# Decoder kernel on 8 cores: q and k kept in DRAM as long rows of the contraction, the first weights loaded from ACT's queue, and the written-out order redrawn

## The chip, the cores and the metric

The kernel runs on all 8 cores of one Trainium2 chip. Each core takes 8 of the 64 sequences and runs the same program; the cores do not talk to each other. The metric is the device time of the slowest core in microseconds, as a median of runs.

## The reference, cut to what matters

A decoder of six sublayers on `x` of 64 sequences x 128 tokens x 128 features, with a context of 120 tokens per sequence. The one that the change touches is the second, a cross attention with 16 heads of 8 features:

```python
x = x + _L0_attn_ref(_layernorm(x), ...)              # state space by FFT, gated
x = x + _L0_xattn_ref(_layernorm(x), ctx, ctx, mask, ...)
x = x + _L0_ffn_ref(_layernorm(x), ...)
x = x + _L1_attn_ref(_layernorm(x), ...)
x = x + _L1_xattn_ref(_layernorm(x), ctx, ...)        # linear attention
x = x + _L1_ffn_ref(_layernorm(x), ...)               # FP4 weights and activations

def _L0_xattn_ref(q, k, v, mask, w_q, b_q, ...):
    Q = split_heads(q @ w_q.T + b_q)                  # 16 heads of 8
    K = split_heads(k @ w_k.T + b_k)
    V = split_heads(v @ w_v.T + b_v)
    scores = einsum('bhqd,bhkd->bhqk', Q, K) / sqrt(8)
    scores = where(mask == 0, -1e9, scores)
    out = einsum('bhqk,bhkd->bhqd', softmax(scores), V)
```

## The kernel before, in words

**Work.** A core's 8 sequences are handled in 4 groups of two (g = 0 to 3), so most steps exist four times; `keys` works on halves of four sequences (i = 0, 1). A step such as `peaks.213` is group 2, sequence 1, fourth quarter of the heads.

**Order.** Nothing is scheduled at run time. `ORDER` (L70) is a text with one list of steps for each engine: TensorE ("tensor"), VectorE ("vector"), ScalarE ("scalar"), GpSimd ("gpsimd") and the queue of SyncE ("sync", which issues nearly all DMAs). `run` calls the steps in that order; each waits on semaphores for what it needs. The number after `@` in TensorE's list is the PSUM bank that the step takes. A step in front that waits therefore holds up all that stand behind it on its engine.

**Scores in six terms.** q and k are float32, the score matmuls are bf16. So each is split into three bf16 parts (high, mid, low): `query_high` (ScalarE, L1274), `query_left` (GpSimd, L1472), `query_mid` (ScalarE, L1278), `query_low` (GpSimd, L1476), and the same for keys (L1263, L1264, L1464, L1268, L1468). Six products of parts make up a score; a pair of heads contracts over 2 x 8 features x 6 terms = 96 rows (`PR`). The features lie on the partitions in another order than the contraction wants, so q and k go through DRAM: `store_keys` and `store_queries` (L1536, L1557) write the parts, some of them two or three times, and `place_keys` and `place_queries` (L1549, L1565) read them back into `k6` and `q6`, one row of the contraction on each partition.

The DRAM tensors before are `s_q [128 features, 6 terms, sequences]` and `s_k` alike. A row of the contraction on one partition holds 8 pairs of heads, and these lie far apart in DRAM: each piece that is read at once is 256 bf16, 512 bytes. A group's q is 384 KB in one DMA of 768 such pieces; a half of the keys is four DMAs of 192 KB.

**The stretch around the change.** `stats1`, `moments1`, `rstd1`, `shift1`, `apply1` (layer norm of group g after `add0`), `turn1`, `xT1`, `queries`, `query_bias`, then the parts, the stores, the placing. `peaks` (TensorE L622, L626) computes the scores once for each row's maximum, which VectorE takes (L1001), 32 times in all; `shifts`, `turn_shifts`, `shift_copy`, `store_shifts` and `place_shifts` put the negative maximum as four more rows under q; `scores` (L645, L649) computes the scores again, transposed and shifted, `exps` (L1302) follows, then `weigh` (L664), `turn_raw`, `turn_on` and `project` (L690), which ends the sublayer of a group. The ones under k that pick the shift of each head are made on VectorE (`head_ones`) and put there by a DMA from ScalarE's queue (`place_ones`, L1320), 128 KB into 4 partitions.

**Filling.** TensorE's list puts other work between: `values` (L604), `kv_rows` (L771) and `kv_sums` (L780) of the later linear attention. VectorE's list puts `table_step` (the FP4 rounding of the last sublayer's weights, 27 steps) between the peaks. `turn_weight` and `place_weight` (L815, L1370) turn these weights on TensorE and copy them on ScalarE; `gate_up.00` (L826) waits for all nine.

**Loads.** SyncE's list issues ctx, states, x in four parts, split, keys, mask, first, rows, early, gu_high, late. `all_first` holds the identity and the transform of the first sublayer.

## Time and profile before

| | us |
|---|---|
| three runs | 175.06, 175.57, 174.29 (median 175.06) |
| profiled execution | 174.95 |
| span of its slowest core (core 4) | 173.2 |
| spans of the 8 cores | 166.3 to 173.2 |
| busy PE / DVE / ACT / POOL | 138.1 / 124.3 / 121.4 / 80.1 |
| DMA | 14584 packets, 10.83 MB |

The span runs from the first to the last instruction of a core; 1.75 us of the profiled execution's time lie outside it. Busy time is an average over the whole span: no engine is busy all the time, and which one holds the others up changes from stage to stage. So the stages are read one by one.

### The profile page before, as it was taken

What the parts mean: (1) busy time and instruction counts of PE and PEld (TensorE: products, weight loads), DVE (VectorE), ACT (ScalarE), POOL (GpSimd) and SP (SyncE); (2) the same over time, 40 slices, a digit from 0 to 9 for tenths busy, and PEclk for the clock granted to TensorE, in tenths of its full rate; (3) what the DMA queues carried; (4) which work ended last, traced back from release to release, by engine and by line L of the source; (5) the groups of instructions that cost most, each with busy time, mean ns of one, the idle gap of its engine ahead of it and who ended that gap; (6) DMA issues with size and microseconds to landing.
All of it is one profiled execution on the core that took longest, in us unless ns stands there. A gap on an engine that the chain in (4) does not pass through costs nothing.

```text
span 173.2 us, 3356 instructions; the slowest of 8 cores (166.3 to 173.2 us)
## 1 busy us (share of the span) xinstructions
PE 138.1 (80%) x1078; PEld 98.0 (57%) x1078; DVE 124.3 (72%) x406; ACT 121.4 (70%) x309; POOL 80.1 (46%) x125
## 2 busy tenths in 40 slices
PE   0098998894929999999999979698886467984973
PEld 0037887662717666777687643586764243553763
DVE  0763999742935997986562863686899978899780
ACT  8737576886433274488999799988976397868551
POOL 8234796999200300013011163404365768899900
PEclk9999999999996999999999999999999969999699
DMA  3898328068589150000000000000000000000011
GB/s 119 150 277 325 87 74 170 13 199 237 147 187 146 35 149 16 4 9 6 6 0 4 2 0 4 0 0 0 6 0 0 0 0 0 0 2 2 30 34 62
DMA packets 14584, 10.83 MB, mean 63 GB/s; under 512 B 1605, under 2 KB 13670, under 8 KB 14566
## 3 DMA queue, kind: packets, MB, share of 16 engines
q1 hardware_dynamic: 14434, 10.48, 23.7%
q10 hardware_dynamic: 132, 0.13, 0.6%
q8 instruction: 9, 0.15, 0.4%
q14 instruction: 9, 0.07, 0.2%
HBM read 6.74 MB, written 3.74 MB: 60 GB/s over the span
## 4 chain that ended last, share of the span: by engine, by line
PE 46%; DVE 17%; ACT 17%; DMA 8%; issue 7%; POOL 2%; SPq 1%; DVEq 0%; POOLq 0%
PE bank L664 5%; PE bank L645 4%; PE bank L649 4%; PE bank L522 4%; DMA all_keys<-in_all_keys 3%; DVE nm L1001 3%; DMA q<-s_q 3%; ACT xn L280 3%; DVE wide L975 3%; PE bank L622 3%; PE bank L846 3%; PE bank L626 2%; PE bank L594 2%; PE bank L505 2%; PE bank L826 2%
## 5 line engine op out<-in xcount | busy, mean ns | idle before, releaser
L270 POOL TENSOR_TENSOR n_rs<-n_mv,neg_half 128x2 f32<-128x2 f32 x28 | 20.0, 719 | 57.6 <-DVE n_mv L265 56.3
L1001 DVE TENSOR_REDUCE nm<-bank 128x4 f32<-128x480 f32 x32 | 19.3, 650 | 8.6 <-PE bank L626 8.6
L280 ACT ACTIVATE xn<-x,n_nb,n_rs 128x128 f32<-128x128 f32 x40 | 17.5, 492 | 7.3 <-DVE n_nb L274 7.3
L1302 ACT ACTIVATE probs<-bank 120x512 f32<-120x512 f32 x32 | 16.7, 614 | 6.5 <-PE bank L649 6.2
L622 PE MATMUL bank<-pen,identb 128*128 128x480 bf16 x32 | 12.3, 383 | 5.9 <-issue 3.2
L826 PE MATMUL bank<-guT,xT 128*128 128x352 f32 x32 | 12.3, 527 | 4.8 <-ACT dnT L1370 3.3
L957 DVE TENSOR_TENSOR x<-bank,x 128x256 f32<-128x256 f32 x12 | 5.0, 420 | 12.6 <-PE bank L690 7.0
L257 DVE BATCH_NORM_STATS2 n_st<-x 128x6 f32<-128x128 f32 x48 | 11.4, 279 | 2.8 <-DMA x<-in_x 2.5
L649 PE MATMUL bank<-q,k 100*128 100x128 bf16 x128 | 12.4, 218 | 0.0
L626 PE MATMUL bank<-k,q 96*128 96x240 bf16 x64 | 12.3, 274 | 0.0
L645 PE MATMUL bank<-penT,identb 128*128 128x512 bf16 x32 | 12.2, 381 | 0.1
L649 PEld LDWEIGHTS bank<-q,k 100*128 100x128 bf16 x128 | 9.9, 97 | 3.9
L826 PEld LDWEIGHTS bank<-guT,xT 128*128 128x128 f32 x32 | 6.6, 220 | 9.0 <-issue 4.7
L1221 ACT COPY xT<-bank 128x256 f32<-128x256 f32 x24 | 8.6, 368 | 3.8 <-PE bank L505 3.6
L1455 POOL TENSOR_TENSOR x<-x,all_rows 128x256 f32<-128x256 f32 x12 | 9.2, 784 | 4.1 <-ACT xn L280 2.1
L522 PE MATMUL bank<-xT,all_late 128*128 128x256 f32 x24 | 7.5, 402 | 2.9 <-ACT xT L1221 2.8
L846 PE MATMUL bank<-dnT,hT 128*128 128x128 f32 (+1 forms) x48 | 7.3, 299 | 2.5 <-ACT hT L1386 2.5
L505 PE MATMUL bank<-all_first,xn 128*128 128x128 f32 x40 | 8.1, 286 | 1.4 <-ACT xn L280 1.2
L594 PE MATMUL bank<-all_keys 128*128 128x512 f32 x2 | 2.1, 1142 | 8.8 <-DMA all_keys<-in_all_keys 8.8
L626 PEld LDWEIGHTS bank<-k,q 96*128 96x128 bf16 x64 | 6.5, 101 | 4.0 <-issue 0.6
L664 PE MATMUL bank<-probs,vbd 120*32 120x128 f32 x256 | 8.6, 276 | 0.0
L846 PEld LDWEIGHTS bank<-dnT,hT 128*128 128x128 f32 (+1 forms) x48 | 6.5, 209 | 3.2 <-issue 2.3
(235 smaller groups left out, 410.5 us busy)
## 6 DMA issues: line engine op xcount, KB each, us to landing
k<-s_k SPq DMA_DIRECT2D x8, 192.0 KB, 6.5
q<-s_q SPq DMA_DIRECT2D x4, 384.0 KB, 6.1
all_late<-in_all_late SPq DMA_DIRECT2D x1, 883.0 KB, 10.1
s_k<-k SPq DMA_DIRECT2D x2, 384.0 KB, 5.0
s_q<-q SPq DMA_DIRECT2D x4, 192.0 KB, 3.2
x<-in_x SPq DMA_DIRECT2D x4, 128.0 KB, 4.5
s_k<-k SPq DMA_DIRECT2D x2, 256.0 KB, 4.9
s_q<-q SPq DMA_DIRECT2D x4, 128.0 KB, 2.9
```

The costliest lines, as they stand in the source:

```text
L270: pool.tensor_tensor(self.rs[:, g, :], self.mv[:, g, :, 1], self.half[:], ALU.pow).then_inc(self.rstd_ready, 1)
L280: last = act.activation(out[:, b, :], x[:, b, :], ACT.Identity, bias=self.nb[:, g, b:b + 1], scale=self.rs[:, g, b:b + 1])
L522: columns.mark(pe.matmul(out[:, 0:W], weight, value, start=True, stop=True), what, g)
L622: pe.matmul(out[:, 0:4 * LC].rearrange("p (h k) -> p h k", h=4), identb[:], pen[:].unsqueeze(1).broadcast_to([P, 4, LC]), start=True, stop ...
L626: last = pe.matmul(out[:, 2 * t * LC:2 * (t + 1) * LC].rearrange("p (h k) -> p h k", h=2), q6[0:PR, g, pair, b * L:(b + 1) * L], k6[0:PR, ...
L645: pe.matmul(out[:].rearrange("p (h q) -> p h q", h=4), identb[:], penT[:].unsqueeze(1).broadcast_to([P, 4, P]), start=True, stop=False)
L649: last = pe.matmul(out[:, at:at + P], k6[0:NR, g, h // 2, h % 2, b * P:(b + 1) * P], q6[0:NR, g, h // 2, b * L:(b + 1) * L], start=False, ...
L664: last = pe.matmul(out[32 * t:32 * t + 32, half_ * P:(half_ + 1) * P], vbd[:, j, 32 * h:32 * h + 32], probs[:, j % 2, h, :], start=(two_ = ...
L826: pe.matmul(out[:, 0:IN], xT[:, g, b * P:(b + 1) * P], guT[:, i, :], start=True, stop=True).then_inc(gu_made, 1)
L846: last = pe.matmul(out[:, b * P:(b + 1) * P], hT[0:n, j % 2, f, :], dnT[0:n, f, :], start=(f == 0), stop=(f == 2))
L1001: dve.tensor_reduce(nm[:, g, b, :, 2 * i:2 * i + 2].rearrange("p j s -> p s j"), banks.of["peak", u][:, 0:4 * LC].rearrange("p (s j k) -> ...
L1302: act.activation(probs[:, j % 2, 4 * i:4 * i + 4, :].rearrange("p h q -> p (h q)"), banks.of["score", u][0:LC, :], ACT.Exp, scale=float(HD ...
```

## The change

**DRAM layout.** The columns of the query and key weights (and their biases) are permuted on the host, so that a partition of q or k is (feature within the pair, pair). The DRAM tensors become one row of the contraction each: `s_q [group, 96, 8 pairs x 256]` and `s_k [half, 96, 8 pairs x 512]`. A row is read back whole: 4096 bytes for q, 8192 bytes for k. `k6` is laid out by halves (i, head of the pair, pair, 512) to take such rows.

**DMAs.** Storing a half of the keys takes 5 DMAs (3 before), storing a group of queries 5 (3 before). Queries now repeat their high part three times, their mid part twice and store the low part once, so the last of the stores is 64 KB (192 KB before). `place_queries` of a group is three DMAs of 32 rows, of which two wait for the high and mid parts only. `place_keys` of a half is two DMAs of 48 rows (four before). `place_shifts` is one (two before), `place_parts` one (three before). `head_ones` and `place_ones` go; `load_ones` on SyncE's list loads the same 128 KB from a new input, between `store_keys.02` and `place_keys.0`.

**Loads.** `load_first` is issued by ScalarE on its own queue, behind `decays`. SyncE's list issues x.0 and split ahead of states; gu_high comes behind `store_queries.02`, gu_low behind `store_queries.20`.

**Order.** All five lists are redrawn. The parts that matter here, after:

```
tensor: ... spectra.0@0 spectra.1@2 turn0.0@3 ... inverse.1@3 any_rows@2 finals.0@0 gates.2@5 gates.3@6
  inverse.2@0 inverse.3@3 mixes.1@6 turn1.0@5 mixes.2@0 queries.0@6 mixes.3@2 finals.1@0 pen_turn@6
  finals.2@3 finals.3@6 kv_rows.0@0 kv_rows.1@6 kv_rows.2@1 turn1.1@3 turn1.2@2 queries.1@5 queries.2@2
  kv_rows.3@3 peaks.000@2 peaks.001@5 peaks.002@4 values.0@7 ... values.1@6 values.2@4 values.3@0
  turn_shifts.0@6 kv_sums.0@5 kv_sums.1@6 queries.3@2 peaks.100@1 ... peaks.112@4 scores.000@0 ...
  scores.013@5 weigh.00@1 turn_shifts.1@0 weigh.01@5 peaks.200@0 ...
vector: ... gating.0 y_cos.3 add0.0 stats1.0 moments1.0 split_biases.0 shift1.0 split_biases.1
  split_biases.2 split_biases.3 gating.1 any_copy split_biases.4 query_bias.0 gating.2 add0.1 pen_copy
  stats1.1 gating.3 moments1.1 add0.2 add0.3 stats1.2 stats1.3 moments1.2 shift1.1 moments1.3 shift1.2 ...
gpsimd: ... y_sin.2 bias0.0 bias0.1 bias0.2 bias0.3 y_sin.3 rstd1.0 query_left.0 query_low.0 rstd1.1 ...
  value_zeros.4 value_zeros.5 value_zeros.6 query_left.1 query_left.2 query_low.1 key_low.1 ...
sync: ... store_keys.02 load_ones place_keys.0 place_parts store_queries.00 store_queries.01
  store_queries.02 load_gu_high place_queries.00 place_queries.01 store_keys.10 store_keys.11
  store_queries.10 store_queries.11 store_queries.12 store_keys.12 place_queries.10 place_queries.11
  store_shifts.0 store_queries.20 load_gu_low place_shifts.0 store_queries.21 store_queries.22
  place_keys.1 place_queries.20 place_queries.21 ...
```

The same stretch before (TensorE): `queries.0 gates.3 values.0 values.1 turn1.1 turn1.2 pen_turn queries.1 queries.2 kv_rows.0 .. kv_rows.2 finals.3 kv_rows.3 peaks.000`, then all 24 peaks up to `peaks.213` ahead of `scores.000`; VectorE: `gating.0 split_biases.2 add0.0 split_biases.3 stats1.0`, and `shift1.1` ahead of `add0.3`; SyncE: `place_queries.0` behind `store_keys.10` and `store_queries.10`, `place_queries.1 place_queries.2 place_keys.1` in a row. `place_weight.0` to `.8` moves behind `apply5.0` on ScalarE.

The diff, cut to its core:

```diff
-    q_dram = nc.dram_tensor("s_q", [P, TERMS, B * L], BF16).ap()
-    k_dram = nc.dram_tensor("s_k", [P, TERMS, B * P], BF16).ap()
-    n_dram = nc.dram_tensor("s_n", [B, 2, 2, PAIRS, L], BF16).ap()
+    q_dram = nc.dram_tensor("s_q", [G, PR, PAIRS * W], BF16).ap()
+    k_dram = nc.dram_tensor("s_k", [2, PR, PAIRS * H2], BF16).ap()
+    n_dram = nc.dram_tensor("s_n", [G, 4, PAIRS * W], BF16).ap()
...
-    k6 = sb("k6", [P, G, PAIRS, 2, W], BF16)
+    k6 = sb("k6", [P, 2, 2, PAIRS, H2], BF16)
...
+            def load_ones():
+                sp.dma_start(k6[PR:NR].rearrange("p i j s w -> p i (j s w)").bitcast(F32),
+                             A["heads"].unsqueeze(1).broadcast_to([4, 2, PAIRS * H2])).then_inc(ones_placed, 16)
...
             def store_keys(i, n):
...
-                at, m = (0, 3, 5)[n], 3 - n
-                sp.dma_start(k_dram[:, at:at + m, i * H2:(i + 1) * H2],
-                             k3[:, i, n].unsqueeze(1).broadcast_to([P, m, H2])).then_inc(k_stored, 16)
+                if n == 0:
+                    sp.dma_start(k_dram[i, 5 * HD:7 * HD].rearrange("r (s w) -> (r s) w", w=H2),
+                                 k3[:, i, 0]).then_inc(k_stored[0], 16)
+                    return
+                for j in range(2):
+                    at, m = ((3, 0)[n - 1], (7, 9)[n - 1])[j] * HD, n + 1
+                    sp.dma_start(k_dram[i, at:at + m * HD].rearrange("(t d) (s w) -> (d s) t w", t=m, w=H2),
+                                 k3[j * P // 2:(j + 1) * P // 2, i, 0:m]).then_inc(k_stored[n], 16)
...
             def place_keys(i):
...
+                for j in range(2):
+                    mine = slice(j * PR // 2, (j + 1) * PR // 2)
+                    sp.dma_start(k6[mine, i, j].rearrange("r s w -> r (s w)"), k_dram[i, mine]).then_inc(k_placed, 16)
...
+            def place_queries(g, n):
+                if n == 0:
+                    sp.wait_ge(q_stored[0], 32 * (g + 1))
+                sp.wait_ge(q_stored[1], 32 * (g + 1))
+                if n == 1:
+                    sp.wait_ge(q_stored[2], 16 * (g + 1))
...
+                for at in ((0, 8 * HD), (4 * HD,))[n]:
+                    mine = slice(at, at + 4 * HD)
+                    sp.dma_start(q6[mine, g].rearrange("r s w -> r (s w)"), q_dram[g, mine]).then_inc(q_placed[g % 2], 16)
...
+    by_dim = np.arange(D).reshape(PAIRS, 2 * HD).T.reshape(-1)
...
+        "wqT": t("L0_xattn_w_q")[:, by_dim], "wkT": t("L0_xattn_w_k")[:, by_dim], ...
```

## Rows read from the trace of the kernel before

**Rows 1.** Stage table: us, busy of PE, PEld, DVE, ACT, POOL, clock, DMA share, GB/s.

```profile
30.80:42.90 12.10, 8.85 (x50) 6.58 (x51) 6.06 (x17) 9.83 (x25) 11.57 (x26) 1.00 0.52 147
48.00:51.30 3.30, 0.06 (x1) 0.03 (x1) 1.24 (x3) 1.10 (x5) 0.00 (x0) 1.00 0.87 195
51.30:55.10 3.80, 3.79 (x16) 2.75 (x17) 1.23 (x4) 1.04 (x4) 0.00 (x0) 0.55 1.20 180
60.90:98.50 37.60, 37.46 (x523) 27.38 (x524) 27.00 (x89) 29.34 (x70) 4.14 (x5) 1.00 0.08 21
```

**Rows 2.** Waits: engine, line, releaser: us in total, times, longest.

```profile
PE bank L622 <- DMA q<-s_q: 2.6, 1, 2.6
...
PE bank L826 <- ACT dnT L1370: 3.3, 1, 3.3
```

**Rows 3.** Line of TensorE's first `scores` matmuls, cores 4 and 7, and core 7's span.

```profile
L645 PE MATMUL bank<-penT,identb x32: 376/381/389, 60.9 to 90.8; 128*128 128x512 bf16 x32
...
L645 PE MATMUL bank<-penT,identb x32: 376/381/389, 54.5 to 84.3; 128*128 128x512 bf16 x32
...
core 7: 166.3 us, clock 0.967
```

**Rows 4.** Chain of waits: start, us, what.

```profile
14.97 0.43 PE bank L581 x2
...
24.17 1.26 DVE b_part L1058
...
25.75 0.67 DVE all_split L1060
...
34.80 2.34 DMA s_q<-q
37.16 5.48 DMA q<-s_q
...
43.46 0.20 PE bank L622
43.66 0.21 PE bank L626 x2
43.87 0.45 PE bank L604 x4
...
48.06 3.25 issue
```

**Rows 5.** SyncE's queue in order of time: start, time to issue, DMAs.

```profile
33.70 1.57 SPq L1557 DMA_DIRECT2D s_q<-q  x3
...
44.46 1.61 SPq L1565 DMA_DIRECT2D q<-s_q  x2
46.12 4.30 SPq L1549 DMA_DIRECT2D k<-s_k  x4
```

**Rows 6.** DMA in short stretches (last two numbers: share of engines, GB/s).

```profile
15.00:16.00 1.00, 1.00 (x4) 0.87 (x4) 0.00 (x0) 0.99 (x3) 0.76 (x1) 1.00 0.97 386
20.00:20.50 0.50, 0.50 (x7) 0.50 (x6) 0.50 (x3) 0.01 (x1) 0.50 (x1) 1.00 0.22 25
27.00:28.00 1.00, 0.60 (x6) 0.47 (x5) 1.00 (x5) 0.71 (x3) 0.81 (x2) 1.00 1.02 170
```

**Rows 7.** DMA landings: 64 KB stores of q; all DMAs of s_k; all of s_q.

```profile
s_q<-q SPq DMA_DIRECT2D x4, 64.0 KB, 2.5
DMA to landing us min/median/max: 3.3/4.9/8.6
DMA to landing us min/median/max: 1.7/3.7/7.8
```

**Rows 8.** Page, residual adds of VectorE: xcount | busy, mean ns | idle before.

```profile
L957 DVE TENSOR_TENSOR x<-bank,x 128x256 f32<-128x256 f32 x12 | 5.0, 420 | 12.6 <-PE bank L690 7.0
```

**Rows 9.** VectorE in order of time: `add0.3`; nine peaks.

```profile
39.27 0.42 DVE L957 TENSOR_TENSOR x<-bank,x 128x256 f32<-128x256 f32 x1 [1.69 <-PE bank L514]
...
55.77 5.16 DVE L1001 TENSOR_REDUCE nm<-bank 128x4 f32<-128x480 f32 x9
```

349 lines of the change are left out of this document (174 added, 175 removed).

## The prediction

> **What bounds the kernel now.** I read the profile in this order. First the table of stages [rows 1]. From 60.9 to 98.5 us TensorE works 37.46 of 37.60 us at a clock share of 1.00: this stretch is TensorE's, and no transfer matters in it (DMA share 0.08). From 30.8 to 42.9 it works 8.85 of 12.10, and from 48.0 to 51.3 nearly not at all, with no other engine busy either, only the DMAs (0.87). In the stretch behind, 51.3 to 55.1, it is busy again, but with the granted clock at 0.55, so mostly at 1.2 GHz, the lower level.
>
> Then the waits and the chain that ended last [rows 2, 4]: the queries of group 0 are stored (2.34 us) and read back (5.48 us), and TensorE stands idle 2.6 us for them ahead of the first peak, at 42.89. The second hole, 3.25 us up to 51.30, is named "issue"; in TensorE's list the next step there is `peaks.100`, which waits for nothing but q of group 1, and SyncE issued that DMA at 44.46 [rows 5]. So its landing took 6.84 us.
>
> Then the same points on the other cores [rows 3]. The first `scores` start at 60.9 us on core 4 and at 54.5 on core 7; the spans are 173.2 and 166.3. From the first scores to the end that is 112.3 and 111.8 us. What a core loses ahead of the scores it carries to its end almost unchanged, and it wins nothing back: the time is made before 61 us, and a microsecond gained there is one gained in the result.
>
> **The change part by part.** The profiled execution took 174.95 us, 0.1 under the median of 175.06; the sum is made against it.
>
> *Long rows.* Reading q and k back with 512-byte pieces keeps the DMA engines full (share 1.02) at 170 GB/s, while weight rows of some kilobytes ran at 386 GB/s with a share of 0.97 [rows 6]. The new rows are 4 and 8 KB. The price of a placing lies between these: 384 KB takes 2.2 us at the old rate and 1.0 at the other. I take 1.2, nearer to the weights since the pieces are like theirs, and about 2 us of latency beside it (the shortest placing of 192 KB landed after 3.3 us [rows 7]). The Trainium skill, "DMA: Bandwidth & Descriptors", Specifications, says that transfers reach line rate from 512 B on. By that the placings would stay as they are; the row speaks against it, and the case where it holds is a rival below.
>
> *The stores.* The last store of a group shrinks from 192 to 64 KB, which lands after 2.5 us [rows 7] against 2.34 now: worth nothing. The two more DMAs in each group and half cost SyncE about 0.5 us each (three take 1.57 [rows 5]). That is counted in the times below. ScalarE's DMA of the ones and VectorE's two small steps for them go; they lie beside other work at 13 to 16 us, worth nothing.
>
> *Ones.* 128 KB into 4 partitions run at 25 GB/s with a share of 0.22, some 4 of 16 engines, and thus about 5 us [rows 6]. Now they stand in SyncE's queue ahead of the first keys. Issued near 21.5, they end near 29, and these engines' share of the keys near 31. The first peaks come at 39: the cover is 8 us, cost nothing.
>
> *Group 0.* Here the order gains. `any_rows` no longer stands ahead of `spectra.0` (0.43). Two bias splits that stood ahead of the first residual add and of its statistics move back (1.26 and 0.67) [rows 4]; `y_cos.3` and a wait for `finals.0` take about 0.5 of that. Against this, GpSimd now has all of `bias0` and `y_sin.3` before `rstd1.0`; worked through, it starts near 25.9, so it is not late. Together 0.43 + 1.26 + 0.67 - 0.5 = 1.9 us. The low store is then issued at 34.8 - 1.9 = 32.9 and landed at 35.4; the last placing DMA goes out near 36.3 (high and mid need not wait for low) and lands 3.3 us later, at 39.6. No other store stands between, only gu_high, whose 256 KB are through by 37. First peak: 39.6 against 42.89.
>
> *Up to group 1.* TensorE then has 8 peaks of 0.41 us (0.20 + 0.21 [rows 4]), 3.3 us, and filler, of which four `values` at 0.45, `kv_sums`, a turn, `queries.3` and `turn_shifts.0` make some 4.1: it reaches `peaks.100` at 47.0. Group 1's q has a longer way than before: VectorE's list puts eleven short steps of about 0.4 us (a residual add is 0.42 [rows 8]) ahead of `shift1.1`. From the query bias at 30.2 that gives 34.8, then `apply1.1`, the turn, `queries.1`, high at 39.1, mid at 40.3, low at 41.2. Its mid stores are issued by 41.1 and landed at 43.5, the placing is out by 44.6 and lands at 48.0. So TensorE stands idle once, for 1.0 us, and `peaks.100` starts at 48.0 against 51.30: 3.3 us. By then `queries.3`, one `kv_sums` and `turn_shifts.0` are done, which come later before: 0.45 + 0.45 + 0.2 = 1.1 us more.
>
> *The clock.* A hole of 3.25 us was followed by 3.8 us at a share of 0.55 [rows 1]; the hole of 2.6 us before it [rows 2] was followed by none. With holes of 1 us I expect none, which is worth 3.8 x 0.45 = 1.7 us.
>
> *What comes next.* `scores.000` to `.013` now stand ahead of group 2's peaks. By 57.2 us TensorE has done 16 peaks, 8 scores and 2 weighs, where before it had 24 peaks at 60.7: in equal work the lead is 3.3 + 1.1 + 1.7 = 6.1 us. Group 2's q and the second keys (384 and 768 KB) are issued from 49.3 to 52.4, land near 56, and are needed at 57.2: hidden, by 1.2 us.
>
> *VectorE.* It then owes 8 peaks at 0.57 (5.16 us for nine [rows 9]), 4.6 us, less the table steps that filled its holes, about 2.2. It has 37.6 - 27.0 = 10.6 us of slack in the stretch that TensorE bounds [rows 1], but little of it early. Between 0 and 2.4 us come back; I take 0.5, near the lower end because of the slack.
>
> *Start and end.* `load_first` on ScalarE's queue is issued at about the same time as before (5 us) and was not what `taps_spectrum` waited for; x.2 and x.3 share the engines with its 256 KB. Cost between 0 and 0.8 us, taken as 0, as those bytes flow in either order. Nine weight copies leave ScalarE's busy stretch for an idle one, and `gate_up.00` no longer waits 3.3 us for the last of them [rows 2]; but behind it ScalarE's own steps up to the first silu hold the end, so I take 0, and 1.5 as the best.
>
> Sum: 174.95 - 6.1 + 0.5 = 169.4 us.
>
> **The rivals.**
>
> *Long rows buy nothing* (12%). The pieces stay at the old rate, or the DMA cuts the rows up again, so that the change does not do what it says. For: a read of DRAM just written may be slow whatever its rows are. Against: rows 6. Both placings are 1.0 us later, the two holes share that: 170.4 us.
>
> *VectorE becomes the bound* (12%). The whole 2.4 us of debt comes back: 171.3 us.
>
> *Group 2 is late* (12%). Keys and q stand in one queue. With the longest landing of q, 7.8 us [rows 7], from 52.4, `peaks.200` starts at 60.2 and not 57.2: 3.0 us, and 1.7 for the clock: 174.1 us. Four key placings took 4.30 us to issue [rows 5], which speaks for it; only two with long rows speak against it.
>
> *Group 1 is late* (8%), the case that ends slower. `shift1.1` now stands behind `add0.3`, which ended last time at 39.7 [rows 9]. I have it at 33.3, since group 3's gate and mix are moved forward. If it stays where it was, all of group 1 is 6.3 us later, `peaks.100` is at 54.3, and a hole of 7 us brings the low clock: 169.4 + 6.3 + 1.7 = 177.4 us. It decides from 3.9 us on, where the gain is under 1%.
>
> *The end gains too* (6%): 167.9 us, from the copies moved out of ScalarE's busy stretch.
>
> The forecast itself gets 50%.
>
> **How the numbers follow.** The likeliest is 169.4. Range: down to 166.6, the last rival with 1.3 less from a mild start; up to 174.3, which takes in all but the slower case. About 1% (1.75 us) is what a measurement of this kernel can tell from no change. Under 173.3 lie the forecast, the first two rivals, the last and a little of the third: 0.77. Within 1%: most of the third and half-way cases of the fourth, 0.14. Slower: 0.09.
>
> **What would show it.** Right, if in the changed kernel the first peak starts near 39.6 and `peaks.100` near 48 on the slowest core, the placings read at over 250 GB/s, the clock stays at 1.00 from 40 to 60 us, and the way from the first scores to the end, allowing for their earlier place in the order, loses nothing. Wrong, if a hole of 3 us or more stands ahead of `peaks.100` or `peaks.200`, if `shift1.1` comes past 38 us, or if VectorE is full from 57 to 80 us with TensorE waiting for banks.

## The result and the profile after

The changed kernel takes 180.31 us (median of 6 runs, 179.44 to 181.93), the kernel before 174.68 us beside it (6 runs, 173.7 to 175.57). The ratio is 1.033, with a 95% interval of 1.025 to 1.040: 3.3% slower, where a gain of 5.6 us was forecast. In some executions the cores of one die run some per cent longer at a lower granted clock; the ratios leave these out, the medians do not, and the profiled executions of `f2_old_rows_mended` (cores 4 to 7) and `f3_one_placing` (cores 0 to 3) are of this kind.

The profiled execution took 180.25 us. First the spans, from the first to the last instruction of a core, and the granted TensorE clock of each:

```profile
core 0: 174.6 us, clock 0.961
core 1: 178.5 us, clock 0.952
core 2: 168.8 us, clock 0.980
...
core 7: 171.9 us, clock 0.960
```

Cores 2 and 7 are no slower than the cores before (166.3 to 173.2 us). Something costs only some cores. The waits of core 1, the slowest, name it:

```profile
DVE pen L930 <- DMA all_first<-in_all_first: 6.1, 1, 6.1
...
PE bank L541 <- DMA all_first<-in_all_first: 4.7, 1, 4.7
...
PE bank L627 <- DMA q<-s_q: 3.2, 2, 2.9
```

The first two rows are new: before, no core shows a wait for `all_first`, which `taps_spectrum` (L541) needs. The third answers to [rows 2], at another place. The stage table of core 1 shows where (us, busy of PE, PEld, DVE, ACT, POOL, clock, DMA share, GB/s), as in [rows 1]:

```profile
44.50:52.90 8.40, 7.43 (x54) 5.60 (x55) 6.17 (x14) 6.60 (x21) 5.44 (x17) 1.00 0.71 170
...
62.30:65.30 3.00, 0.08 (x5) 0.07 (x2) 0.43 (x1) 0.37 (x1) 0.00 (x0) 1.00 0.93 223
65.30:72.00 6.70, 6.70 (x44) 4.43 (x45) 5.13 (x10) 0.71 (x2) 0.00 (x0) 0.75 0.22 66
```

The hole of 3.3 us ahead of `peaks.100` is down to 0.65, and a hole of 3 us with full DMA engines stands ahead of `peaks.200`. (The slowest core before showed the first hole at its largest: in the mean of the eight cores it was 1.6 us and is now 0.7, while the hole ahead of `peaks.200` went from 0.7 to 2.3.) The stretch at a low clock that followed the old hole (0.55 for 3.8 us) follows the new one (0.75 for 6.7 us), and costs as much: 6.7 x 0.25 = 1.7 us. The end is longer too. TensorE's `gate_up` of the last sublayer, before and after:

```profile
L826 PE MATMUL bank<-guT,xT 128*128 128x352 f32 x32 | 12.3, 527 | 4.8 <-ACT dnT L1370 3.3 <-ACT xT L1221 1.5
```
```profile
L833 PE MATMUL bank<-guT,xT 128*128 128x352 f32 x32 | 14.8, 618 | 3.6 <-ACT xT L1228 3.5
```

The same 32 matmuls take 2.5 us more, since more of them run at the lower clock.

One slow core says little where eight differ by 10 us. So all runs below are read in one table, with four stretches averaged over the eight cores of the profiled execution: from the start to VectorE's first product (`products.0`), from there to the first `peaks` matmul, on to the last of the 32 `scores` blocks, and from that to the end. The last number is the mean span.

```
                          start  to first   to last   to end   mean
                                  peaks      scores            span
before                     16.3    25.2       46.1      82.3   169.9
after                      18.7    23.6       48.6      83.8   174.7

e1_first_sp                16.6    23.9       49.1      84.1   173.7
e2_before_first_act        16.0    25.1       46.4      82.6   170.1
e3_first_act_at_once       16.2    23.4       49.1      84.1   172.8
e11_states_second          15.4    23.8       48.9      84.1   172.2

e4_rows_in_old_order       16.0    24.8       49.6      82.1   172.3
e9_new_order_old_rows      16.3    24.5       46.7      84.2   171.7
e5_short_pieces            15.9    24.2       50.0      84.0   174.1

e7_old_tail                16.0    23.6       49.1      82.2   170.9
e12_turn_first             15.8    23.6       49.8      84.7   174.0
e8_gpsimd_tail             15.5    23.9       49.6      96.0   185.0

e6_keys_early              16.5    23.6       54.9      85.0   179.9
f1_all_mended              15.9    24.0       49.3      81.8   171.0
f2_old_rows_mended         15.8    25.0       49.3      82.6   172.8
f4_keys_by_act             16.0    24.0       50.2      82.2   172.3
f3_one_placing             15.8    23.7       48.1      82.2   169.9
f5_both                    16.2    23.7       48.9      82.1   170.9

g1_before_start_mended     15.8    25.7       46.5      83.3   171.2
g2_same_first_act          15.5    25.7       46.5      82.8   170.6
```

The change costs 2.4 us at the start, gains 1.6 up to the first peaks, loses 2.5 on the way to the last scores and 1.5 behind them: 4.8 us of mean span. Three losses, and so three questions.

### The profile page after: what moved, and what is told of

It reads as the page before. It is cut to its first block, busy times and chain, and to the rows that moved or that the text cites. A ratio compares the mean times of both kernels' runs of the same rounds, so it can differ in the third digit from the quotient of the medians.

```text
span 178.5 us, 3389 instructions; the slowest of 8 cores (168.8 to 178.5 us)
## 1 busy us (share of the span) xinstructions
PE 138.4 (78%) x1078; PEld 99.0 (55%) x1078; DVE 127.9 (72%) x404; ACT 121.8 (68%) x309; POOL 79.5 (45%) x125
## 2 busy tenths in 40 slices
DMA packets 8806, 10.83 MB, mean 61 GB/s; under 512 B 1496, under 2 KB 7292, under 8 KB 8588
## 4 chain that ended last, share of the span: by engine, by line
PE 41%; DMA 16%; ACT 14%; DVE 14%; issue 5%; SPq 5%; POOL 4%; DVEq 0%
DMA all_first<-in_all_first 7%; DMA q<-s_q 5%; PE bank L527 4%; PE bank L671 3%; PE bank L853 3%; PE bank L656 3%; PE bank L651 3%; PE bank L627 3%; PE bank L557 3%; DVE nm L1002 3%; PE bank L631 2%; PE bank L833 2%; DMA all_states<-in_all_states 2%; ACT xn L286 2%; POOL k L323 2%
## 5 line engine op out<-in xcount | busy, mean ns | idle before, releaser
L833 PE MATMUL bank<-guT,xT 128*128 128x352 f32 x32 | 14.8, 618 | 3.6 <-ACT xT L1228 3.5
L627 PE MATMUL bank<-pen,identb 128*128 128x480 bf16 x32 | 12.8, 400 | 3.9 <-DMA q<-s_q 3.2
L631 PE MATMUL bank<-k,q 96*128 96x240 bf16 x64 | 12.8, 284 | 0.0
L833 PEld LDWEIGHTS bank<-guT,xT 128*128 128x128 f32 x32 | 7.6, 252 | 9.0 <-issue 7.2
L656 PE MATMUL bank<-q,k 100*128 100x128 bf16 x128 | 12.4, 218 | 0.0
L510 PE MATMUL bank<-all_first,xn 128*128 128x128 f32 x40 | 7.5, 280 | 2.0 <-ACT xn L286 1.5
L337 DVE SCALAR_TENSOR_TENSOR k<-k,q 128x352 f32<-128x352 f32 (+1 forms) x12 | 7.9, 668 | 0.2 <-ACT q L333 0.2
L323 POOL TENSOR_TENSOR k<-k,qh_rs 128x352 f32<-128x352 f32 x8 | 7.1, 899 | 1.5 <-DVE qh_sc L314 1.4
```

Of the source, the lines that this page charges most:

```text
L627: pe.matmul(out[:, 0:4 * LC].rearrange("p (h k) -> p h k", h=4), identb[:], pen[:].unsqueeze(1).broadcast_to([P, 4, LC]), start=True, stop ...
L631: last = pe.matmul(out[:, 2 * t * LC:2 * (t + 1) * LC].rearrange("p (h k) -> p h k", h=2), q6[0:PR, g, pair, b * L:(b + 1) * L], k6[0:PR, ...
L656: last = pe.matmul(out[:, at:at + P], k6[0:NR, g // KB, h % 2, h // 2, keys_at:keys_at + P], q6[0:NR, g, h // 2, b * L:(b + 1) * L], start ...
L833: pe.matmul(out[:, 0:IN], xT[:, g, b * P:(b + 1) * P], guT[:, i, :], start=True, stop=True).then_inc(gu_made, 1)
```

## The start: why `all_first` is late

Four kernels. Two of them move one word in the lists:

```diff
 e1:  "sync":   ... load_x.2 load_x.3
+               load_first load_rows load_early load_late ...
 e1:  "scalar": ... decays
-               load_first
 e2:  the kernel before, with the opposite move
```

> The changed kernel with one thing undone: load_first is again SyncE's tenth DMA, behind load_x.3, in the one queue with all other loads. Theory (the start was lost because all_first comes late when its load is issued by ScalarE on its own queue): the wait of taps_spectrum for all_first (4.7 us on the slowest core of the changed kernel) is gone, the first products start near 17.2 us instead of 21.3, and the time falls from 180.3 by about 4 us to 176; the hole of 2.9 us ahead of peaks.200 and the longer way from the last scores to the end stay, so it stays about 1% slower than the kernel before. Rival (the wait only takes the place of another one that ends as late, such as the states or the masks): products at 20 us or later and a time over 179.

Measured: 177.87 us, ratio to before 1.018 (1.013 to 1.023). The wait is gone and products start at 16.6 us in the mean. The time fell by 2.4 us, not by 4: 4.1 was the slowest core's share alone, and the others had lost less.

> The kernel before with only this changed: load_first is issued by ScalarE on its own queue, behind decays. Theory: the late landing of all_first does the same here, 3 to 4.5 us at the start, of which nothing is won back: 178 to 179 us, ratio 1.02 to 1.025. Rival (the cost belongs to the changed order of the first steps, or is covered here by any_rows and by waits for x): 175 to 176 us, the same as before.

Measured: 174.69 us, ratio 0.998 (0.994 to 1.002). My theory missed: in the kernel before the same move costs nothing. So it is not "ScalarE's queue" as such.

```diff
 e3:  "scalar":
+               load_first key_zeros.20 key_zeros.21 key_zeros.30 decays
-               key_zeros.20 key_zeros.21 key_zeros.30 decays load_first
 e11: "sync":
-               load_ctx load_x.0 load_split load_states load_x.1
+               load_ctx load_states load_x.0 load_split load_x.1
```

> The changed kernel with load_first as ScalarE's very first step, on its own queue still, but issued at about 1 us and not at 6.4. It tells two causes of the late landing apart. If it is the late issue (6.4 us instead of 5.1, behind decays, which waits for the states), all_first lands by 10 us and the time is as in the kernel with load_first on SyncE, about 176 us. If it is the sharing (its 256 KB beside x.2, x.3, rows, early and late in the other queue, all served at once), it lands little earlier than 15 us, or takes its share from the states and x.0, which come later in turn: 178 us or more.

Measured: 177.8 us, ratio 1.018 (1.013 to 1.024), as e1. The time fits the second case (178), the mechanism the first: `all_first` lands at 4.3 to 6.0 us on all cores, nothing is late in its place (products at 16.2 us), and the kernel is as fast as the one with the load on SyncE.

> The changed kernel as it is, load_first issued by ScalarE behind decays, with one move: load_states is SyncE's second DMA again, ahead of x.0 and split, as in the kernel before. Theory (all_first is late where ScalarE issues it after SyncE has issued rows, early and late, 1.6 MB that then share the engines with it; decays waits for the states): decays is done 0.6 to 1 us earlier, load_first is issued at 4.3 to 5.5 us on most cores, its landing falls from 10 us to 6 to 8, products start near 16.5 and the time is about that of e1_first_sp, 178. Rival (the second queue itself costs, whenever it is issued): products at 19 us and 180.

Measured: 178.24 us, ratio 1.015 (1.007 to 1.023), also as e1, with the start of the products even earlier (15.4 us). Both leave the load on ScalarE's own queue. The rival is out, and what decides is when the load is issued. Inside the changed kernel it can be read from two cores. Two views of each: the list in order of time, and the DMA issues (last number: us from issue to landing). Core 2:

```profile
5.22 0.38 ACTq L1214 DMA_DIRECT2D all_first<-in_all_first  x1
```
```profile
all_first<-in_all_first ACTq DMA_DIRECT2D x1, 256.5 KB, 7.6
```
Core 1:

```profile
5.70 0.43 SPq L1529 DMA_DIRECT2D all_early<-in_all_early  x1
6.17 0.43 SPq L1529 DMA_DIRECT2D all_late<-in_all_late  x1
6.37 0.20 ACT L1239 ACTIVATE edec<-all_states 64x1 f32<-64x1 f32 x1 [1.25 <-DMA all_states<-in_all_states]
6.38 0.38 ACTq L1214 DMA_DIRECT2D all_first<-in_all_first  x1
```
```profile
all_first<-in_all_first ACTq DMA_DIRECT2D x1, 256.5 KB, 11.8
```

`decays` waits for the states, which the new list loads fourth instead of second. Where they come late, ScalarE issues `load_first` behind SyncE's `load_early` and `load_late`. Over the 24 cores of after, e2 and e11: issued by 5.3 us it lands 5.2 to 8.1 us later, issued from 5.8 on 9.2 to 11.8 us later (8.1 and 8.5 between). What happens in between is in the bytes of the two queues on core 1, from 6 to 12 and from 14 to 16 us (packets, MB, share of the engines; q1 is SyncE's queue, q10 ScalarE's):

```profile
q1 hardware_dynamic: 811, 1.26, 88.1%
q10 hardware_dynamic: 7, 0.01, 0.6%
```
```profile
q1 hardware_dynamic: 133, 0.47, 65.8%
q10 hardware_dynamic: 64, 0.11, 19.6%
```

At 12 us, 5.6 us after its issue, hardly a byte of `all_first` has moved (0.01 MB), and afterwards it gets a fifth of the engines. In SyncE's own queue it would have stood ahead of these 1.6 MB. The Trainium skill, "DMA: Bandwidth & Descriptors", Queues, rings and completion order, says that each DMA engine takes turns between the queues it has work for, packet by packet. These rows agree that the queues share the engines, but not that they take turns one for one, at least not by the packets that this profile counts: 811 to 7, and later 133 to 64. The larger packets (0.47 MB / 133 = 3.5 KB against 1.7) are thus only a part of the uneven share, 3.4 to 1 at best.

## The rows: length against number

```diff
 e4:  the changed kernel's code, under the lists of the kernel before
 e9:  the code of the kernel before (short rows), under the changed lists, load_first on SyncE
 e5:  e1 with gaps, so that the same DMAs read short pieces (q 512 bytes, k 1024)
-    q_dram = nc.dram_tensor("s_q", [G, PR, PAIRS * W], BF16).ap()
-    k_dram = nc.dram_tensor("s_k", [2, PR, PAIRS * H2], BF16).ap()
+    q_dram = nc.dram_tensor("s_q", [G, PR, PAIRS, W + GAP], BF16).ap()
+    k_dram = nc.dram_tensor("s_k", [2, PR, PAIRS, H2 + GAP], BF16).ap()
```

> The changed kernel's long rows (new layouts in DRAM and SBUF, ones from DRAM, each store waited for by itself) under the old lists of steps for every engine, with load_first on SyncE. It shows what the rows alone are worth. The prediction's theory (long rows are read back faster): 384 KB in about 1.2 us instead of 2.2, first peaks and peaks.100 each 1 us earlier, 173 to 174 us. Rival (long rows move no more bytes in a microsecond: in the changed kernel 213 to 262 GB/s stood in the first placing at a full DMA share): no better than before, 174.5 to 176 us, the three to four more DMAs on SyncE costing up to 1 us.

Measured: 177.13 us, ratio 1.015 (1.010 to 1.020). The rows by themselves make the kernel before slower by 1.5%, more than even the rival allowed. First peaks come 0.4 us earlier, and then 3.5 us are lost on the way to the last scores; `peaks.100` waits 4.3 to 5.1 us.

> The other half of e4: the layouts, stores and placings of the kernel before (rows of 512 bytes, 4 DMAs for a group of queries instead of 8, ones copied by VectorE and placed by ScalarE) under the changed kernel's lists of steps, with load_first on SyncE. If the loss sits in the larger number of DMAs that SyncE issues, group 2 is ready about 2.4 us earlier than in e1_first_sp and the time is near 175.5; with the changed order's loss behind the last scores, 2 us, it does not get under 174.5. If the order alone makes the loss: 177.5 to 178, as e1_first_sp.

Measured: 176.52 us, ratio 1.012 (1.008 to 1.017): between the two expectations. The way from first peaks to last scores is 46.7 us, 2.4 less than in e1, and in e4, under the old lists, it was 3.5 longer than before. Under either set of lists the middle stretch is lost with the rows' code. The end of 84.2 us belongs to the lists.

> The changed kernel with load_first on SyncE (as e1_first_sp) and one thing more: the rows of q and k in DRAM get a gap of 64 bytes behind every 512 bytes of q and every 1024 bytes of k, so that the placings read short pieces again, with the same number of DMAs, the same bytes and the same lists of steps. Compared with e1_first_sp (177.87 us) it gives the worth of the length of a row alone. The prediction's theory (384 KB in 1.2 us with long rows, 2.2 with short ones): group 0 and group 2 placed 1 us later, 179 us. Rival (the DMA engines move a byte of these placings at the same rate either way): 177.5 to 178.2, and issue to landing unchanged at 5.9 us for the keys.

Measured: 178.62 us, ratio 1.026 (1.018 to 1.033), against e1's 1.018 (1.013 to 1.023). The pieces were short indeed (12838 packets, 26 of them of 8 KB or more, against 8806 and 218 in e1). The two intervals overlap: the length of a row is worth 0.75 us by the medians, 1.3 by the ratios and 0.9 in the middle stretch, and none of these is clear of nothing.

That hardly a byte goes faster is seen in the placing of the first half of the keys, 768 KB, before on core 4 and after on core 1 (last two: share of the DMA engines, GB/s):

```profile
26.00:30.00 4.00, 3.35 (x24) 2.82 (x23) 3.64 (x15) 2.67 (x7) 2.58 (x6) 1.00 0.88 180
```
```profile
31.00:34.00 3.00, 2.65 (x19) 1.96 (x18) 2.18 (x8) 2.17 (x7) 0.82 (x1) 1.00 0.83 172
```

180 / 0.88 = 205 and 172 / 0.83 = 207 GB/s for a full share: the same with pieces of 512 bytes and with rows of 8 KB. In the two holes it is 195 / 0.87 = 224 before [rows 1] and 223 / 0.93 = 240 after. Over stretches of some microseconds the gain thus lies between nothing and 7%, where the forecast's 384 KB in 1.2 us asked for 328 GB/s. Single microseconds scatter more, up to 271 / 0.99 = 274 from 64 to 65 us after. The 170 GB/s of [rows 6] was one microsecond out of a mean of 205, and the weights' 386 GB/s is a rate that these stretches do not come near. That the DMA cuts the long rows up again, which the prediction allowed for, is out: the packets fell from 14584 to 8806, and 218 have 8 KB or more (18 before). The Trainium skill ("DMA: Bandwidth & Descriptors", Specifications) puts the least transfer for line rate at 512 bytes; the prediction set this aside, and these rows agree with it in that pieces of 512 bytes are hardly slower.

What the code brings instead is DMAs. A group of queries is stored in five and placed in three, before in three and one. SyncE's queue on core 1, to be read beside [rows 5] (start, time from the first DMA's start to the last one's end, with any wait between them, DMAs):

```profile
42.86 1.22 SPq L1548 DMA_DIRECT2D s_k<-k  x2
44.18 2.52 SPq L1572 DMA_DIRECT2D s_q<-q  x4
46.79 0.54 SPq L1566 DMA_DIRECT2D s_q<-q  x1
47.41 1.21 SPq L1548 DMA_DIRECT2D s_k<-k  x2
48.72 1.63 SPq L1585 DMA_DIRECT2D q<-s_q  x3
50.86 0.48 SPq L1591 DMA_DIRECT2D s_n<-nT  x1
51.43 1.22 SPq L1572 DMA_DIRECT2D s_q<-q  x2
52.70 0.58 SPq L1529 DMA_DIRECT2D gu_low<-in_gu_low  x1
53.33 0.36 SPq L1597 DMA_DIRECT2D q<-s_n  x1
53.79 1.83 SPq L1572 DMA_DIRECT2D s_q<-q  x2
55.72 0.53 SPq L1566 DMA_DIRECT2D s_q<-q  x1
56.43 0.77 SPq L1559 DMA_DIRECT2D k<-s_k  x2
57.32 1.65 SPq L1585 DMA_DIRECT2D q<-s_q  x3
```

These are 25 DMAs in 16.1 us. The rows add up to 14.5 us, 0.58 for each DMA with the short waits inside them: SyncE is nearly full. The second keys' last store, issued at 48.04, has landed by 51.05, but their placing goes out at 56.43, 5.4 us later, behind everything that the list puts ahead of it. Group 2's queries go out at 57.32, 12.8 us behind the first peaks (44.51); before, they went out as the second of two at 44.46, about 2 us behind them. They landed at 65.2, where TensorE wanted them at 62.3. This is what the trace shows; that the number of DMAs is all of the difference between e9 and e5 (3.3 us in the middle stretch, 2.1 in the medians) is argued, since e5 also waits for each store by itself and takes its ones from DRAM.

## Group 2: six attempts at the hole

```diff
 e6 (on e1):
-  store_shifts.0 store_queries.20 load_gu_low place_shifts.0 ... place_keys.1 place_queries.20 place_queries.21
+  store_shifts.0 place_keys.1 store_queries.20 place_shifts.0 ... place_queries.20 place_queries.21 load_gu_low
 f1 (on e7_old_tail, below): load_gu_low behind store_keys.02, and
+  store_shifts.0 store_queries.20 store_queries.21 place_shifts.0 place_keys.1 store_queries.22 place_queries.20 ...
```

> e1_first_sp with two steps moved in SyncE's list: place_keys.1 directly behind store_shifts.0, three places earlier, and load_gu_low behind place_queries.21 instead of ahead of place_shifts.0. Theory (group 2 is late because SyncE issues one DMA after another from 44 to 56 us, and the 768 KB of keys start only at 53.6, after the engines stood at a share of 0.35 from 50 to 54): the keys are through by 53, the queries of group 2 land near 58, the hole of 3.0 us ahead of peaks.200 falls to 0.5 or less, and the time from 177.9 to about 175.5. Rival (the low part of group 2's queries is made late, or peaks.200 waits for its own three DMAs whatever is ahead of them): the hole stays over 2 us and the time over 177.

Measured: 183.25 us, ratio 1.053 (1.044 to 1.062), 5 us worse. Both moves cost, and no run tells their shares apart: `scores.000` now waited up to 3.0 us for the shifts behind the keys, and the table of gu_low, which VectorE's `table_step` needs, came last. On core 3 VectorE stands idle for 7.47 us until it has landed, and from 60 us on TensorE and ScalarE stand idle too (one instruction of VectorE, then the stage table):

```profile
60.89 0.69 DVE L1126 TENSOR_REDUCE w_am<-gu_high 128x32 f32<-128x512 f32 x1 [7.47 <-DMA gu_low<-in_gu_low]
...
60.00:62.00 2.00, 0.00 (x0) 0.00 (x0) 1.11 (x2) 0.00 (x0) 0.00 (x0) 1.00 0.48 101
```

> e7_old_tail (175.3 us, load_first on SyncE and the old lists behind the scores) with SyncE's list changed once more: load_gu_low back where the kernel before has it, behind store_keys.02, and place_keys.1 issued before store_queries.22 and the queries' placings, right behind place_shifts.0. It repairs what e6_keys_early did wrong: there the keys went ahead of the shifts, and the table that VectorE's table steps need went last. Theory (group 2 is late because its 768 KB of keys and 384 KB of queries start at 53.6 us, after a stretch in which the engines stood at a share of 0.35): keys from 50.6, queries of group 2 landed by 58, the hole ahead of peaks.200 under 1 us, 173 us, which would be faster than the kernel before. Rival (gu_low at 20 us only delays the first keys, and the keys ahead of the low part of the queries only change the order in which the same bytes arrive): a hole of 2 us and more, 175 us.

Measured: 175.7 us, ratio 1.009 (1.006 to 1.012); its base e7 has 1.008 (1.003 to 1.012). The hole ahead of `peaks.200` shrank from 2.4 to 0.8 us in the mean, as expected, and nothing was gained: `scores.000` start some 1 us later behind `peaks.100`, and on seven cores a wait of 1.0 to 2.2 us stands ahead of `scores.100`. SyncE's queue tells more (core 4; then the single DMAs of its first and last row, ns from least over median to most):

```profile
50.80 3.08 SPq L1569 DMA_DIRECT2D k<-s_k  x2
53.99 0.36 SPq L1576 DMA_DIRECT2D s_q<-q  x1
54.80 3.89 SPq L1595 DMA_DIRECT2D q<-s_q  x3
```
```profile
L1569 SPq DMA_DIRECT2D k<-s_k x2: 313/1515/2717, 50.8 to 51.2; - x2
L1595 SPq DMA_DIRECT2D q<-s_q x3: 303/303/309, 54.8 to 58.4; - x3
```

The same two and three DMAs took 0.77 and 1.65 us in the changed kernel. The three placings of queries are not slow to issue, 0.30 us each; the third goes out at 58.4 because it waits for the low part, whose store is issued at 53.99 and lands 4.3 us later. The second placing of the keys is: 2.72 us for one DMA, against 0.41 in the changed kernel, and 2.3 to 2.7 on five of the eight cores. All behind it on SyncE is late by that. Why this one is slow no run shows.

> e9_new_order_old_rows (176.5 us: short rows, 4 DMAs for a group of queries) with the same repairs as f1_all_mended: old lists behind the scores, load_gu_low early, place_keys.1 ahead of the last store of group 2. If long rows pay for their eight DMAs once SyncE's list is in a good order, f1 is faster than this one by about 1 us. If the DMAs that SyncE issues cost more than the rows give back, this one is faster: from 176.5 by 1.9 for the end and 1 to 2 for the hole of 0.3 to 2.0 us ahead of peaks.200, 173 us.

Measured: 177.0 us (174.3 to 178.8), too scattered for a ratio; its question stays open. One of its four executions can be compared, at 174.3 us, less than any of f1. But in the profiled one cores 0 to 3 need 48.8 us for the middle stretch, hardly less than f1 (49.3), with 2.0 to 2.3 us of waiting ahead of `peaks.200`. So the 2.4 us that the old rows save under e9's list are not seen under this one.

```diff
 f4 (on e7): "sync" loses place_keys.1, "scalar": ... sums_copy.1 place_keys.1 exps.000 ...
 f3 (on e7): one placing for a group of queries
-    for at in ((0, 8 * HD), (4 * HD,))[n]:
-        sp.dma_start(q6[mine, g]..., q_dram[g, mine])
+    sp.dma_start(q6[0:PR, g].rearrange("r s w -> r (s w)"), q_dram[g])
 f5: both
```

> e7_old_tail with place_keys.1 issued by ScalarE on its own queue behind sums_copy.1, at about 51 us, where ScalarE has nothing to do until 54; SyncE's list only loses it. Theory (SyncE's serial issue holds group 2: keys at 53.6 although stored by 47): keys landed by 57, queries of group 2 by 58.5, the hole ahead of peaks.200 under 1 us, 173.5 us. Rival (768 KB at 51 us take the engines from the placing of the shifts, issued at 50.3, and scores.000 start later by what peaks.200 gains): 175.3 us, as in f1_all_mended.

Measured: 177.78 us (of four executions, one of them at 262.9), ratio 1.023 (1.013 to 1.034), worse than its base by 2.5 us: even the rival was too mild. The mechanism of the start came back with the roles changed. Core 3, 53 to 55 us, ScalarE's queue q10 carrying the keys:

```profile
q10 hardware_dynamic: 68, 0.43, 93.5%
q1 hardware_dynamic: 2, 0.00, 0.2%
```

Two packets of SyncE's queue in 2 us, and in that queue stand the placing of the shifts (16 KB, issued at 50.53, 0.3 us behind the keys' second placing) and three small stores. The four packets of 4 KB that the placing consists of move between 56 and 57 us, when the keys are through. `scores.000` needs them and starts at 57.84, behind 3.0 us of idle time:

```profile
57.84 0.59 PE L661 MATMUL bank<-penT,identb 128*128 128x512 bf16 x1 [3.04 <-issue]
```

> e7_old_tail (175.3 us) with the three placing DMAs of a group of queries made into one DMA of 384 KB that waits for all three parts: six DMAs for a group instead of eight, the same long rows. Theory (SyncE issues without a pause from 44 to 56 us at about 0.6 us a DMA, so each DMA less is 0.6 us there): the hole ahead of peaks.200 falls from 2.3 to 1 us, the first peaks stay within 0.3 us (one placing waits for the low part, two issues less), 174.3 us. Rival (the bytes are the limit, and starting the high part early hides latency): first peaks 0.5 to 1 us later, the hole unchanged, 176 us.

Measured: 174.68 us, ratio 1.006 (0.999 to 1.013). The middle stretch is 48.1 us against 49.1 (47.3 against 48.8 on cores 4 to 7 alone), first peaks unchanged, and the hole ahead of `peaks.200` is 1.4 us against 2.4. Two DMAs fewer for a group give 1 us there, which agrees with the count; the intervals of the two ratios do not separate it from e7.

> f3_one_placing and f4_keys_by_act together. If SyncE's issue is what holds groups 1 and 2, the two add up: 172.5 to 173, faster than the kernel before. If the bytes in the queue are, nothing is gained over the better of the two: 174 to 175.

Measured: 175.44 us, ratio 1.011 (1.003 to 1.019): no sum, since f4's part is a loss.

## The end: whose order is it

```diff
 e7 (on e1): the lists of TensorE, VectorE, ScalarE, GpSimd from scores.303, add1.3, exps.300, query_left.3 on as before
 e8 (on e1): only GpSimd's, from gamma.2 on
 e12 (on e1), GpSimd:
-  h_taking.00 h_unscaling.00 x_taking.3 h_scaling.10 x_unscaling.3 h_scaling.11
+  h_taking.00 x_taking.3 x_unscaling.3 h_unscaling.00 h_scaling.10 h_scaling.11
```

> e1_first_sp with the lists of TensorE, VectorE, ScalarE and GpSimd from about scores.303 on (exps.300, add1.3, query_left.3) put back as in the kernel before. Theory (the new order behind the scores loses by itself, whatever came ahead): from the last scores to the end 82.2 us instead of 84.2, on every core, and 176 us. Rival (the longer way is the granted clock, which falls because of the holes before 64 us, or work left over from the stretch of the scores): still 83.5 to 84.5 from the last scores to the end, and 177.5 to 178.

Measured: 175.29 us, ratio 1.008 (1.003 to 1.012). From the last scores to the end 82.2 us, as before, with everything ahead of them unchanged. So the lists behind the scores lose 1.9 us by themselves; neither holes earlier nor work left over is needed. The clock is only a part of it. The fourth block of eight `gate_up` in TensorE's list, and the stage table of the same stretch, e1 (core 3) and then e7 (core 6). e1:

```profile
155.93 5.03 PE L843 MATMUL bank<-guT,xT 128*128 128x352 f32 x8 [0.55 <-ACT xT L1238]
```
```profile
155.90:161.00 5.10, 5.07 (x10) 2.99 (x11) 2.55 (x6) 2.67 (x6) 4.92 (x6) 0.50 0.00 2
```

e7:

```profile
153.67 2.60 PE L843 MATMUL bank<-guT,xT 128*128 128x352 f32 x8 [0.55 <-ACT xT L1238]
```
```profile
153.60:156.30 2.70, 2.63 (x10) 1.64 (x11) 2.70 (x9) 1.73 (x4) 2.70 (x4) 1.00 0.00 0
```

5.03 us at a granted clock of 0.50 (1.2 GHz), 2.60 at 1.00 (2.4 GHz). But four of e1's cores run this block at 2.60 too, with 12.3 to 12.4 us for all 32 `gate_up`, and still need 83.7 us in the mean to the end; the other four need 84.5. What all cores of e1 have is a wait of 1.83 us for GpSimd ahead of that block, at `turn5.3` (L520). Core 2, with no low clock in the block:

```profile
151.75 0.41 PE L520 MATMUL bank<-all_first,k 128*128 128x128 f32 x2 [1.83 <-POOL k L359]
152.71 2.60 PE L843 MATMUL bank<-guT,xT 128*128 128x352 f32 x8 [0.55 <-ACT xT L1238]
```

The block starts 64.0 to 65.0 us behind the last scores on the cores of e1 and 64.1 on those of the changed kernel, 61.9 to 62.3 on those of e7 and of the kernel before.

> e1_first_sp (177.9 us) with one thing moved in GpSimd's list: x_unscaling.3 directly behind x_taking.3, ahead of h_unscaling.00 and h_scaling.10; nothing else. Theory (turn5.3 waits 1.8 us for this step at 63.6 us behind the last scores, and the last gate_up and all behind it with it): from the last scores to the end 83 us instead of 84.2 to 84.5, 176.5 us. Rival (h_unscaling.00 is then late for the first hidden turns, or the loss sits in ScalarE's and VectorE's lists): no change, or slower.

Measured: 178.55 us, ratio 1.028 (1.021 to 1.035), and 84.7 us at the end. (`x_taking.3` moves too, as the edit shows.) The rival was right: the wait moves on. Core 7, TensorE and then ScalarE:

```profile
154.21 0.44 PE L520 MATMUL bank<-all_first,k 128*128 128x128 f32 x2 [0.77 <-DVE k L1164]
156.73 4.09 PE L843 MATMUL bank<-guT,xT 128*128 128x352 f32 x8 [2.08 <-DVE k L1164]
```
```profile
155.21 0.50 ACT L342 ACTIVATE q<-k 128x352 bf16<-128x352 f32 x1 [0.86 <-POOL k L333]
155.74 0.59 ACT L343 ACTIVATE q<-q,floor 128x352 bf16<-128x352 bf16 x1
156.24 0.35 ACT L1238 COPY xT<-bank 128x256 f32<-128x256 f32 x1
```

`turn5.3` now waits 0.77 us and not 1.83, but its copy on ScalarE (`xT5.3`, L1238) stands behind a step (`h_steps.10`, L342) that waits for the GpSimd step just moved back, so the last `gate_up` starts 2.5 us behind the turn; all eight cores show a wait of 2.1 us there. In the changed lists `x_unscaling.3` stands further back on GpSimd, `x_adding.3` on VectorE and `xT5.3` on ScalarE than in the lists before, and one move passes the wait from one to the next.

> e1_first_sp with only GpSimd's list from gamma.2 on put back as in the kernel before; the other engines keep the changed lists. Theory (the loss of 2 us behind the scores comes from h_scaling.10 and h_unscaling.00, which GpSimd now does before x_unscaling.3, so that turn5.3 waits 1.8 us for it and the last gate_up run behind that hole): 82.5 us from the last scores to the end instead of 84.2, and 176.2 us. Rival (the place_weight copies, the order of VectorE's steps or the missing turn_weight ahead of gate_up do it): 83.5 or more, and 177.5 to 178.

Measured: 189.39 us, ratio 1.085 (1.080 to 1.090). GpSimd in its old order between engines in their new one waits for parts that come later, and they for it: 96.0 us to the end, with waits of about 5 and 4.5 us on TensorE for ScalarE's `xT5` copy and for GpSimd. Which steps of the new lists must go back to win the 1.9 us stays open; neither change to one engine's list alone gained anything.

## Does the step that came right gain anything

> The kernel before (short rows, its own lists) with only the start of group 0 mended as in the changed kernel: shift1.0 ahead of split_biases.2 and .3, which stood ahead of the residual add and its statistics; any_rows behind finals.0 and any_copy behind gating.2; and the three DMAs of the split biases made one, since they stand ahead of store_queries.00 on SyncE (2.36 us). Theory (group 0's way was held by these steps, and a microsecond gained ahead of the first scores stays): first peaks 23.9 us behind the products instead of 25.2, ratio 0.990 to 0.995, 173 us. Rival (the placings of group 1 and the second keys, which follow in the same queue, land when they did, so the hole ahead of peaks.100 grows by what the first peaks gain): no change, 174.5 us.

Measured: 174.3 us, ratio 1.004 (1.000 to 1.007), first peaks 25.7 us behind the products, which start 0.5 us earlier (15.8 against 16.3). The rival said "no change" and was right in that, but not by its mechanism: the first peaks themselves did not come earlier, 41.4 us from the start against 41.5. The gain of 1.3 to 1.6 us that the changed kernel makes here is in the new lists as a whole (e9 0.7) and the rows' code (e4 0.4), not in the three moves that I had priced.

> g1_before_start_mended with load_first issued by ScalarE on its own queue behind decays, as in e2_before_first_act. There it left the median as it was, but two cores waited 3 and 6 us for all_first. If the median of the slowest core follows the cores whose load goes out ahead of SyncE's rows and early loads, it is as g1 or 0.3 us better; if one core in eight is late in most executions, it is 1 to 2 us slower than g1.

Measured: 174.71 us, ratio 1.004 (1.001 to 1.007), as g1. All its loads of `all_first` were issued by 5.35 us and landed within 7.7, in line with the section on the start.

No version beat the kernel before. The nearest are e2, f3, g1 and g2, all within 0.6% of it.

## Why the prediction was wrong, step by step

- **"Start: cost between 0 and 0.8 us, taken as 0."** Wrong, and the bound with it. It costs 4.1 us on the slowest core (products at 21.3 against 17.2) and 2.4 in the mean and in the time. I took the time of issue as the same (about 5 us; it is 6.0 to 6.9 on six of the eight cores) and did not follow what ScalarE waits for: `decays`, and behind it the states, which the same change had moved from second to fourth. "Those bytes flow in either order" left out that a DMA issued behind 1.6 MB in the other queue waits: the first packet of `all_first` moved at 11.5 us, 5.1 behind its issue on core 1.
- **"Long rows: 384 KB in 1.2 us, at over 250 GB/s."** Wrong. 207 GB/s at a full share in the keys' placing, before 205, and 240 against 224 in the holes. It was the rival at 12%, by its first reason (the old rate) and not by its second (rows cut up). I took the weights' load as the near row because its pieces are long; a stretch of 4 us of the old placing, in place of one of 1 us, would have shown the old rate at 205.
- **"Two more DMAs in each group and half cost SyncE about 0.5 us each."** Wrong count: four more for each group of queries, none for a half of the keys (two more stores, two fewer placings). The duration was about right (0.58). The step also treated SyncE's time as an addition to single stores; between 42.9 and 59.0 us it is a queue with next to no room, and all of it comes ahead of group 2.
- **Group 0.** Right in direction. Predicted 3.3 us earlier, measured 1.6 against the start of the products (25.2 to 23.6; on the two slowest cores 25.7 to 23.2), and g1, which makes the moves that were priced at 1.9 us, brings nothing at the first peaks.
- **Group 1.** Right. From first peaks to `peaks.100` 8.4 us were forecast, 52.87 - 44.51 = 8.36 were measured; the hole is 0.65 us, not 1.0, and it ends as expected with q of group 1, whose last placing lands at 52.78. But the 3.3 us to be won there were the slowest core's: in the mean the hole had 1.6 us to give. The rival (`shift1.1` past 38 us) did not come: it ran at 39.25 us on core 1, of which 4.1 are the start.
- **"Group 2's q and the second keys land near 56 and are needed at 57.2: hidden, by 1.2 us."** Wrong. They came 2.9 us late. This was the rival at 12%, and with 3.0 us it had the size of the hole. It named half of the cause, keys and q in one queue, and took the landing as long (7.8 us; it was 6.5 to 6.6 for the three placings). The forecast took 52.4 as the time of the last issue; counted by the new lists it is 57.32 + 1.65 = 59.0, and with the 4.1 us of the start taken off still 2.5 us later.
- **Clock, 1.7 us gained.** Wrong as a consequence: the low stretch follows a hole, and the hole had moved, not gone.
- **VectorE as the bound.** Rightly kept low: in the hole at 62.3 VectorE is idle too (busy 0.43 of 3.00 us). No run isolates the 0.5 us that the sum takes for it.
- **End, 0.** Wrong by 1.5 us (82.3 to 83.8), on the side for which no bound was set. I looked only at the nine weight copies, which did move as said (the wait for ScalarE ahead of `gate_up.00` is 1.8 instead of 3.3 us, and the first `gate_up` starts 48.8 us behind the last scores instead of 49.4), and took the rest of four redrawn lists as neutral. In them the last `gate_up` block waits for three steps that moved back, and starts 2 us later.
- **The chances.** The cases listed as under 173.3 us add up to 0.80 and a little more, not 0.77; nothing hangs on it.

The forecast added gains of single steps against the old trace. It costed ScalarE's queue and the order behind the scores at nothing, and SyncE's list with half of a group's new DMAs and none of their effect on group 2. The three losses sit in these terms.

## What to carry to other kernels

Before a load is moved to another engine, find what that engine waits for at that point: a second DMA queue shares the same engines, and a load issued a microsecond too late can stand behind megabytes that one queue would have kept behind it (here 1.6 MB, and 4.1 us on the slowest core). A layout that makes each DMA longer is paid for in the number of DMAs: count those of the issuing engine between two points on the path, multiply by the time that one takes to issue, and hold it against the time between them. Lists that were made together are changed together; half of a new order can be worse than either whole. And a hole read on the slowest core can be twice what the mean core has to give.

## What the hardware showed that was not expected

- The two queues share unevenly, and both times what was issued first kept the engines. `all_first` got 0.6% and then 19.6% of them beside SyncE's loads; the keys on ScalarE's queue (6.3 KB a packet) took 93.5% and left SyncE's queue two packets in 2 us. A 16 KB placing issued at 50.53 us held TensorE until 57.84.
- The time to issue a DMA is not constant: the second placing of a half of the keys took 0.41 us in the changed kernel and 2.72 in f1. A row that merges DMAs hides whether it is this or a wait between them: the three placings of 3.89 us in f1 took 0.30 us each.
- Reading back what was just stored ran at 205 to 240 GB/s for a full share, over stretches of 3 to 4 us, with little between pieces of 512 bytes and rows of 4 and 8 KB, where weight rows had run at 386 / 0.97 = 398.
